# A graph-network kernel in which SyncE fetches some of the gathered tiles row by row, and ScalarE begins the streaming transfers

### Which function is being tuned?

```python
h = relu(layernorm(x))
m = h[src] * (softplus_b05(rbf @ W1 + b1) @ W2 + b2) + (edge_f @ W3 + b3)
x = x + segment_sum(m, dst)                       # message layer
h = relu(layernorm(x))
ef = concat([h[src], h[dst]], -1)
att = relu(ef @ W_lin.T + b_lin)
ex = exp(att - segment_max(att, dst)[dst])
alpha = ex / segment_sum(ex, dst)[dst]
x = x + segment_sum(alpha * ef, dst) @ W_out.T + b_out   # softmax layer
```

### What does the change do?

GpSimd no longer gathers the last tile of 31 message chunks (the odd ones) and of 29 softmax chunks (those whose number leaves 1, 2 or 4 by 5). SyncE fetches each of these tiles with 128 transfers of one row each, whose starting byte is read from a table into a register, 32 registers at a time. VectorE turns the indices of these tables into byte positions beforehand. The consumer waits on a semaphore of its own for the fetched tile. All the streaming transfers that SyncE began are begun by ScalarE, from places within its own sequence of work.

```diff
+ROWS_AT_ONCE = 32
+FETCHED1 = [k for k in range(CHUNKS) if k % 2 and SIZES[k] == K]
+FETCHED2 = [k for k in range(CHUNKS2) if k % 5 in (1, 2, 4) and SIZES2[k] == K2]
...
+def fetch_rows(nc, sp, at, row, table, tile, landed):
+
+    size = tile.shape[1] * 4
+    by_byte = table.bitcast(mybir.dt.uint8).rearrange("n c -> (n c)").unsqueeze(0)
+    for p0 in range(0, P, ROWS_AT_ONCE):
+        _, starts = nc.values_load_multi_w_load_instructions(
+            at[row:row + 1, p0:p0 + ROWS_AT_ONCE], engines=[mybir.EngineType.SP], min_val=0, max_val=(NODES_PAD - 1) * size,
+            skip_runtime_bounds_check_because="an index of an edge is below the number of nodes")
+        for p, start in enumerate(starts, p0):
+            sp.dma_start(tile[p:p + 1, :].bitcast(mybir.dt.uint8), by_byte[:, bass.ds(start, size)]).then_inc(landed, 16)
...
         def _(sp):
+            sp.wait_ge(s.row_at_ready, 2)
+            for i, k in enumerate(FETCHED1):
                 if k >= 2:
-                    sp.wait_ge(s.z_ready, STEP_AT[k - 1])
-                sp.dma_start(rbf[k % 2][:, 0:SIZES[k] * P], d.rbf_t[:, STARTS[k] * P:STARTS[k + 1] * P]).then_inc(s.rbf_in[k % 2], 16)
...
+                    sp.wait_ge(s.msg_ready, GROUP_AT[k - 1])
+                fetch_rows(nc, sp, m.row_at1, i, d.h1_tab, g[k % 2][:, SIZES[k] - 1, :], s.fetched1_in[k % 2])
...
-                for t in range(SIZES[k]):
+                for t in range(SIZES[k] - (k in FETCHED1)):
...
+            def after_scan(k):
+                to_rows(k)
+                store(k)
+                if k + 2 < CHUNKS:
+                    load_edge(k + 2)
+                zero_v(k)
...
+                if n == STEP_AT[k + 1] - 1 and k + 2 < CHUNKS:
+                    load_rbf(k + 2)
                 if n >= LAG and n - LAG == STEP_AT[STEPS[n - LAG][0] + 1] - 1:
-                    to_rows(STEPS[n - LAG][0])
+                    after_scan(STEPS[n - LAG][0])
...
+                if k in FETCHED1 and n + 1 == STEP_AT[k + 1]:
+                    dve.wait_ge(s.fetched1_in[k % 2], 16 * P * len([j for j in FETCHED1 if j <= k and j % 2 == k % 2]))
...
+            for i, k in enumerate(FETCHED2):
+                if k >= G2:
+                    sp.wait_ge(s.q_ready, BLOCKS * (k - G2 + 1))
+                fetch_rows(nc, sp, m.row_at2, i, d.tab2, g[k % G2][:, K2 - 1, :], s.fetched2_in[k % G2])
...
-                for t in range(SIZES2[k]):
+                for t in range(SIZES2[k] - (k in FETCHED2)):
...
+                if k in FETCHED2:
+                    pe.wait_ge(s.fetched2_in[k % G2], 16 * P * by_row)
```

More of the change, by code:

```diff
@@ L118, in tiles_arrived @@
     k, z, _ = STEPS[n]
-    return sum(2 * c for j, y, c in STEPS if y == z and j <= k and j % 2 == k % 2)
+    by_row = [j for j in FETCHED1 if j <= k and j % 2 == k % 2 and STEPS[STEP_AT[j + 1] - 1][1] == z]
+    return sum(2 * c for j, y, c in STEPS if y == z and j <= k and j % 2 == k % 2) - len(by_row)
+def fetch_rows(nc, sp, at, row, table, tile, landed):
[7 more added lines that the diff above has]
+            sp.dma_start(tile[p:p + 1, :].bitcast(mybir.dt.uint8), by_byte[:, bass.ds(start, size)]).then_inc(landed, 16)
 def over_channels(ap, n=C):
@@ L198, in _ @@
             act.dma_start(m.sources[:, :], d.src_rows).then_inc(s.sources_in, 16)
+            act.dma_start(m.row_at1[:, :], d.src_fetched1).then_inc(s.row_at_in, 16)
+            act.dma_start(m.row_at2[:, :], d.src_fetched2).then_inc(s.row_at_in, 16)
             for h in range(2):
@@ L268, in prepare @@
     ch.then_wait(nc.vector.tensor_tensor(m.link[:, :], m.link[:, :], m.same[:, 0:1], ALU.mult))
+    dve.wait_ge(s.row_at_in, 32)
+    for at, size in ((m.row_at1, 4 * C), (m.row_at2, 8 * C)):
+        nc.vector.tensor_scalar(at[:, :], at[:, :], float(size), None, ALU.mult).then_inc(s.row_at_ready, 1)
     dve.wait_ge(s.w_in, 80)
@@ L366, in _ @@
         def _(sp):
-            def load_rbf(k):
+            sp.wait_ge(s.row_at_ready, 2)
+            for i, k in enumerate(FETCHED1):
                 if k >= 2:
-                    sp.wait_ge(s.z_ready, STEP_AT[k - 1])
-                sp.dma_start(rbf[k % 2][:, 0:SIZES[k] * P], d.rbf_t[:, STARTS[k] * P:STARTS[k + 1] * P]).then_inc(s.rbf_in[k % 2], 16)
[L372 to L397, removed]
+                    sp.wait_ge(s.msg_ready, GROUP_AT[k - 1])
+                fetch_rows(nc, sp, m.row_at1, i, d.h1_tab, g[k % 2][:, SIZES[k] - 1, :], s.fetched1_in[k % 2])
             sp.wait_ge(s.rows1_stored, 16 * CHUNKS)
@@ L477, in _, with load_rbf, load_edge, zero_v @@
         def _(act):
+            def load_rbf(k):
+                if k >= 2:
+                    act.wait_ge(s.z_ready, STEP_AT[k - 1])
+                act.dma_start(rbf[k % 2][:, 0:SIZES[k] * P], d.rbf_t[:, STARTS[k] * P:STARTS[k + 1] * P]).then_inc(s.rbf_in[k % 2], 16)
+            def load_edge(k):
+                if k >= 2:
+                    act.wait_ge(s.hw_ready, GROUP_AT[k - 1])
+                act.dma_start(edge[k % 2][:, 0:SIZES[k] // 2 * P],
+                              d.ef_t[:, STARTS[k] // 2 * P:STARTS[k + 1] // 2 * P]).then_inc(s.ef_in[k % 2], 16)
+            def zero_v(k):
+                half = SIZES[k] // 2 * C
+                act.dma_start(v_rows[:, STARTS[k] * C:STARTS[k + 1] * C].rearrange("p (j n) -> p j n", n=half),
+                              zeros[:, 0:half].unsqueeze(1).to_broadcast([P, 2, half])).then_inc(s.v_zeroed, 16)
+            def store(k):
+                act.wait_ge(s.rows1_ready, k + 1)
+                act.dma_start(s1_rows[:, STARTS[k]:STARTS[k + 1], :], rows[:, 0:SIZES[k], :]).then_inc(s.rows1_stored, 16)
+            def after_scan(k):
[4 more added lines that the diff above has]
+                zero_v(k)
             def softplus(n):
@@ L505, in node_starts @@
                 act.dma_start(m.start[:, :], d.cnt_tab[0:NODES_PAD, :].rearrange("(p b) o -> p (b o)", b=NB)).then_inc(s.start_in, 16)
+            for k in range(2):
+                load_rbf(k)
+                load_edge(k)
             nc.scalar.preload_act_table_set("natural_log_exp_and_others")
@@ L519, in _ @@
                 if n == STEP_AT[STEPS[n][0] + 1] - 1:
-                    to_rows(STEPS[n][0])
+                    after_scan(STEPS[n][0])
         @block.vector
@@ L891, in _ @@
         def _(sp):
[L892 to L903, removed]
             sp.dma_start(wb[0:C, :], d.wlin_t[C:2 * C, 0:C]).then_inc(s.wb_in, 16)
@@ L960, in spread_mask, with load_b @@
                     nc.scalar.copy(some(tile, k)[:, :, 1:], same).then_inc(s.mask2_ready, 1)
+            def load_b(k):
+                act.dma_start(vin[:, 0:SIZES2[k], :], v_rows[:, STARTS2[k]:STARTS2[k + 1], :]).then_inc(s.v_in, 16)
             def turn_b(k):
@@ L968, in turn_b @@
                 nc.scalar.copy(full(b_run, k)[:, :, 1:], vin[:, 0:SIZES2[k], :].rearrange("p t c -> p c t")).then_inc(s.vct_ready, 1)
+                if k + 1 < CHUNKS2:
+                    act.wait_ge(s.vct_ready, k + 1)
+                    load_b(k + 1)
             def weights(k, b):
@@ L993, in max_to_rows @@
                 nc.scalar.copy(max_rows[:, 0:SIZES2[k], :], full(mx, k)[:, :, 1:].rearrange("p c t -> p t c")).then_inc(s.max_copied, 1)
+                act.wait_ge(s.max_copied, k + 1)
+                act.dma_start(maxima_rows[:, STARTS2[k]:STARTS2[k + 1], :], max_rows[:, 0:SIZES2[k], :]).then_inc(s.max_stored, 16)
             def num_to_rows(k):
@@ L999, in num_to_rows @@
                 act.sem_inc(s.rows2_ready, 1)
+                act.dma_start(s2_rows[:, STARTS2[k]:STARTS2[k + 1], :], rows[:, 0:SIZES2[k], :]).then_inc(s.rows2_stored, 16)
+            load_b(0)
             act.wait_ge(s.carries_zero, 1)
@@ L1212, in logits @@
                 nc.tensor.matmul(out[:, :, 0:1], m.ident[:, :], highest, start=False, stop=False, skip_group_check=True)
-                pe.wait_ge(s.gather2_in[k % G2], 16 * sum(SIZES2[k % G2:k + 1:G2]))
+                by_row = len([j for j in FETCHED2 if j <= k and j % G2 == k % G2])
+                pe.wait_ge(s.gather2_in[k % G2], 16 * (sum(SIZES2[k % G2:k + 1:G2]) - by_row))
+                if k in FETCHED2:
+                    pe.wait_ge(s.fetched2_in[k % G2], 16 * P * by_row)
                 nc.tensor.matmul(out[:, :, 1:], m.ident[:, :], g[k % G2][:, 0:SIZES2[k], c].rearrange("p t c -> p c t"),
@@ L1370, in __init__ @@
         self.sources_in = sem("sources_in")
+        self.row_at_in = sem("row_at_in")
+        self.row_at_ready = sem("row_at_ready")
+        self.fetched1_in = [sem(f"fetched1_in{q}") for q in range(2)]
+        self.fetched2_in = [sem(f"fetched2_in{q}") for q in range(G2)]
         self.iota_ready = sem("iota_ready")
@@ L1389, with __init__ @@
 class Dram:
-    def __init__(self, nc, x, src, dst_ext, dst_rows, rbf_t, ef_t, W1, b1, W2, b2, W3, b3, wlin_t, b_lin, wout_t, b_out, out):
```

(13 more changed lines are left out.)

### What did one profiled run look like?

The page is one execution under the profiler, slowest core; times in us unless marked ns, Lnnn a source line. Parts: engine busy times, 40 slices in busy tenths (PEclk is TensorE's granted clock), DMA queues, the critical chain, the costliest instruction groups (busy, mean ns, idle before and its releaser), DMA issues. The chain is left out here.

```text
span 4321.3 us, 26539 instructions
## 1 busy us (share of the span) xinstructions
PE 2265.6 (52%) x6940; PEld 1200.3 (28%) x6940; DVE 2703.3 (63%) x4176; ACT 1719.3 (40%) x1950; POOL 3205.1 (74%) x3383
## 2 busy tenths in 40 slices
PE   4766876777777776666623333333333333333345
PEld 2433433443433443344611111111111111111124
DVE  6545454455454544444537787777877778777896
ACT  2222222222222222222215565555655556555572
POOL 5777777777777777777667777777777777777775
PEclk7676566566666556655556566666666666666666
DMA  5454454454454445454124444444444444444452
GB/s 183 153 168 154 153 163 158 153 168 154 153 167 154 153 152 170 153 160 122 55 72 138 165 166 156 149 154 165 166 156 144 159 166 163 156 140 165 159 176 84
DMA packets 180246, 653.36 MB, mean 151 GB/s; under 512 B 62544, under 2 KB 62924, under 8 KB 165503
## 3 DMA queue, kind: packets, MB, share of 16 engines
q1 hardware_dynamic: 71377, 485.49, 31.4%
q0 software_dynamic: 107968, 165.26, 14.9%
q10 hardware_dynamic: 750, 0.91, 0.1%
HBM read 379.26 MB, written 272.16 MB: 151 GB/s over the span
## 5 line engine op out<-in xcount | busy, mean ns | idle before, releaser
L409 POOL DMA_INDIRECT h_src<-h_tab,sources x1612 | 1528.5, 948 | 518.9 <-issue 480.0
L937 POOL DMA_INDIRECT fetched<-tab,sources x1612 | 1523.5, 945 | 491.2 <-issue 491.2
L1214 PE MATMUL zb_ps<-fetched,ident 128*128 128x496 f32 (+7 forms) x440 | 408.1, 1019 | 1061.9 <-DMA fetched<-tab,sources 1061.9
L438 PE MATMUL hw<-w_twice,soft 128*128 128x128 f32 x1612 | 528.9, 427 | 589.1 <-DVE msg L594 589.0
L572 DVE TENSOR_SCALAR zc<-z,b1h 128x512 f32<-128x512 f32 x248 | 161.4, 651 | 856.4 <-PE z L423 854.8
L438 PEld LDWEIGHTS hw<-w_twice,soft 128*128 128x128 f32 x1612 | 384.7, 295 | 956.2 <-issue 931.5
L481 ACT ACTIVATE lg<-zc 128x512 f32<-128x512 f32 x248 | 136.5, 550 | 1246.5 <-DVE zc L572 1245.7
L1087 DVE TENSOR_TENSOR_SCAN units<-mask,zb_ps 128x512 f32<-128x512 f32 (+7 forms) x220 | 255.4, 1161 | 440.9 <-PE zb_ps L1214 425.1
L440 PE MATMUL hw<-w_twice,edge 128*128 128x128 f32 x1612 | 471.2, 392 | 0.0
L973 ACT ACTIVATE wt<-wt 128x496 f32<-128x496 f32 (+7 forms) x220 | 130.9, 595 | 801.5 <-DVE wt L1090 800.8
L1210 PE MATMUL zb_ps<-units,ident 128*128 128x496 f32 (+7 forms) x440 | 309.8, 797 | 245.2 <-DVE pw_ps L1091 239.2
(11 more groups left out here) (214 smaller groups left out, 3358.4 us busy)
## 6 DMA issues: line engine op xcount, KB each, us to landing
rbf<-in_rbf_t SPq DMA_DIRECT2D x62, 1664.0 KB, 9.5
s<-rows SPq DMA_DIRECT2D x48, 1984.0 KB, 7.0
edge<-in_ef_t SPq DMA_DIRECT2D x62, 832.0 KB
v<-zeros SPq DMA_DIRECT2D x62, 832.0 KB
s<-rows SPq DMA_DIRECT2D x62, 832.0 KB, 4.5
vin<-v SPq DMA_DIRECT2D x48, 992.0 KB, 5.0
maxima<-max_rows SPq DMA_DIRECT2D x48, 992.0 KB, 4.5
h_src<-h_tab,sources POOLq DMA_INDIRECT x1612
```

What stands on the lines that cost most here:

```text
L409: nc.gpsimd.indirect_dma_start(g[k % 2][:, t, :], None, d.h1_tab, bass.IndirectOffsetOnAxis(m.sources[:, edge_at:edge_at + 1], 0)).then_in ...
L438: nc.tensor.matmul(out[:, at:at + P], soft[k % 2][:, col:col + P], m.w2_twice[:, :], start=(r == 0), stop=False, skip_group_check=True)
L937: nc.gpsimd.indirect_dma_start(g[k % G2][:, t, :], None, d.tab2, bass.IndirectOffsetOnAxis(m.sources[:, edge_at:edge_at + 1], 0)).then_inc ...
L1214: nc.tensor.matmul(out[:, :, 1:], m.ident[:, :], g[k % G2][:, 0:SIZES2[k], c].rearrange("p t c -> p c t"), start=False, stop=True, skip_gr ...
```

### How fast was the old version?

| | |
|---|---|
| time, median of 3 runs | 4322.94 us (4322.81 to 4323.14) |
| time of the profiled execution, its span | 4323.15 us, 4321.3 us |
| GpSimd busy | 3205.1 us, 74% |
| VectorE busy | 2703.3 us, 63% |
| TensorE busy | 2265.6 us, 52% |
| ScalarE busy | 1719.3 us, 40% |
| HBM traffic | 151 GB/s over the span |

### Did it help?

Run time went down by 1.6%.

The changed kernel takes 4255.16 us (4254.34 to 4255.40, 4 runs) against 4322.88 us (4322.52 to 4323.14, 4 runs): a ratio of 0.9843, 95% interval 0.9832 to 0.9855. It is 67.7 us faster, where 70.9 us were forecast.

The account below looks back on a forecast made before the run. The prediction took GpSimd's rate of starting gathers, about 1.25 us each, to bound both long stages: 4322.9 us less 75 us for 60 gathers, with 4 us given back, is 4252 us, range 4240 to 4440 us.

Parts of the forecast that it names:

- 60 gathers fewer are 60 x 1.25 us less: Both long stages: gathers start about every 1.25 us, so taking 31 + 29 away saves 75 us if SyncE keeps up.
- SyncE keeps up: Both long stages: SyncE fetches 128 rows at 0.48 us, 61 us before register loads, while GpSimd does the other gathers.
- the fit is close: Fetched tile of 61 us just fits 64 us (message stage, little slack) or 63 us (softmax stage, third buffer).
- The price of the other side: Rows at 0.53 us, tile 68 us: SyncE paces message stage, softmax gains nothing, about 4416 us; slower by over 0.2%: 0.33.
- ScalarE can begin the streams: ScalarE, busy for 40%, has room to issue the streams; their loads still start most of a chunk ahead.
- The 4 us given back: Starts and ends of stages: 4 us of the 75 us gain is lost again.

### Why was the prediction right, and which terms were off?

**The main cause: GpSimd's rate of starting gathers sets both long stages, and 60 gathers fewer are 60 x 1.25 us less.** This was forecast, and it is shown. With the 60 gathers skipped and nearly no rows fetched in their place the kernel took 4252.97 us; with all gathers kept and only the streaming transfers moved to ScalarE it took 4326.73 us. The difference is 73.8 us, and the changed kernel, at 4255.16 us, has nearly all of it. It is the start of a gather that is saved and not its traffic: the changed kernel brings the same rows in by SyncE and keeps the gain but for 2.2 us. In its trace the message loop is 37.9 us shorter (31 gathers) and the softmax loop 35.7 us (29 gathers), 1.22 and 1.23 us each. The Trainium skill, in "Perfetto Trace Analysis", section "DMA Instruction — SWDGE (GPSIMD)", says that the profiled end of such an instruction is that of descriptor generation and not of the data's movement. The trace agrees: a softmax gather's instruction took 0.945 us and its data landed 2.6 us after the issue (median of the kernel before), yet one started every 1.25 us.

**That SyncE keeps up was right, but its terms were not.** The forecast sized a fetched tile at 128 x 0.48 = 61 us before register loads, from two transfers with a fixed address that took 0.43 and 0.44 us. With the address in a register, a row took 0.23 us and rows started 0.32 us apart: 128 x 0.32 = 41 us. The loads, which the forecast named but did not price, took 4 x 2.2 = 8.7 us. Some 9 us more are 3.1 us in loads and 5.0 us in transfers that took longer than their median (a load up to 8.1 us, a transfer up to 1.3 us), and pauses between them. The sum is 58.9 us in the message stage, near the forecast 61 by errors that cancel: that was luck. With the loads added, the forecast's 0.48 us a row would have given 61 + 8.7 = 70 us, which does not fit into 64.

**That the fit is close was right.** In the message stage SyncE has the 63.9 us of 51 gathers for each fetched tile. It took 58.9 us and then waited 5.1 us, of which some 2 us pass in any case until the messages of its own last row are formed. So it had about 3 us left. One more instruction in each row, with rows fetched as float32 from positions in elements, used this up: 64.6 us a tile, and the kernel took 4470.69 us, slower than before the change.

**The price of the other side was too low.** The forecast's way to a slower kernel was a fetched tile of 68 us, which would pace the message stage at 68 us where a pair of chunks took 65 us before (31 x 3 = 93 us) and leave the softmax stage with no gain. The kernel with float32 rows tests this sum, and two terms are missing from it. In the message stage a wait of 2.2 us on average between one tile and the next, for the messages of the tile's own rows, comes on top of the tile. By 64.6 us against 65 us nothing would be lost, and by 64.6 + 2.2 us 31 x 1.8 = 56 us; the stage up to the first gather of the node stage took 56.5 us longer than before the change (2090.8 against 2034.3). In the softmax stage not only the gain goes. All 29 tiles lie in the first 48 chunks, and the last seven chunks, 124 gathers or 155 us, have none. The 29 tiles have 48 x 31 - 29 = 1459 gathers to hide behind, 1824 us or 63 us each. With 67.5 us a tile the softmax loop took 2090.5 us, 112.7 us more than in the changed kernel and 77 us more than before the change.

**That ScalarE can begin the streams at next to no cost in the loops was right.** With this part alone the loops took 2019.4 and 2013.8 us, against 2018.6 and 2013.5.

**The 4 us given back were 5.6 us**, most of it at the end of the message stage: from the last message gather to the first of the node stage 19.9 us, against 15.7. The kernel before (first fence) and the changed one (second), in order of time (start us, us):

```profile
2048.69 0.94 POOL L409 DMA_INDIRECT h_src<-h_tab,sources  x1 [0.30 <-issue]
...
2051.74 0.31 DVE L591 TENSOR_TENSOR msg<-h_src,hw 128x128 f32<-128x128 f32 x1 [1.02 <-PE hw L442]
...
2059.96 0.32 SPq L385 DMA_DIRECT2D s<-rows  x1
2063.77 0.48 SPq L680 DMA_DIRECT2D wab<-in_wlin_t  x1
...
2064.41 0.94 POOL L668 DMA_INDIRECT agg<-s,last_i  x1 [14.77 <-POOLq L324]
```

```profile
2011.81 0.94 POOL L404 DMA_INDIRECT h_src<-h_tab,sources  x1 [0.30 <-issue]
...
2016.86 0.31 DVE L620 TENSOR_TENSOR msg<-h_src,hw 128x128 f32<-128x128 f32 x1 [1.84 <-DMA h_src<-h_tab]
...
2025.08 0.33 ACTq L491 DMA_DIRECT2D s<-rows  x1
2025.44 0.45 ACTq L486 DMA_DIRECT2D v<-zeros  x1
2031.12 0.49 SPq L709 DMA_DIRECT2D wab<-in_wlin_t  x1
...
2031.76 0.94 POOL L697 DMA_INDIRECT agg<-s,last_i  x1 [19.01 <-POOLq L345]
```

With the gathers skipped and nearly no rows fetched, the same place:

```profile
2010.07 0.94 POOL L404 DMA_INDIRECT h_src<-h_tab,sources  x1 [0.30 <-issue]
...
2014.38 0.31 DVE L620 TENSOR_TENSOR msg<-h_src,hw 128x128 f32<-128x128 f32 x1 [1.05 <-PE hw L437]
...
2029.28 0.94 POOL L697 DMA_INDIRECT agg<-s,last_i  x1 [18.26 <-POOLq L345]
```

Three things are seen. The zeroing of `v` now follows the last store of rows instead of preceding it, and SyncE's wait at the end of the stage ends with this zeroing (14.8 us, `DMA v<-zeros`). So from the start of that store to the next stage's first transfer 6.0 us pass (2031.12 - 2025.08) and not 3.8. With only the streams moved to ScalarE the whole stretch was 17.9 us: that order cost 2.2 us of the 4.2. Next, the last tile of the last chunk is one that SyncE fetches, so the last gather starts one gather earlier, but the last messages do not come earlier with it: with nearly no rows fetched the stretch is already 19.2 us, 1.3 us more, and the last messages begin 4.31 us behind the last gather (2014.38 - 2010.07) and not 3.05 (2051.74 - 2048.69). So the last of the 31 gathers taken from the message stage saves nothing. Last, in the changed kernel these messages wait 1.84 us for SyncE's last row, where with nearly no rows fetched they wait 1.05 us for TensorE; this goes with the 0.7 us that are left, 19.9 against 19.2.

### What carries over to other kernels?

Where one engine's rate of starting transfers bounds a stage, each transfer handed to an idle queue is worth its whole period (here 1.23 of 1.25 us), as long as the helper's time for its share, and the wait before it may begin again, stay below the time of what is left: here 58.9 us and a wait of some 2 us in 63.9. Size the helper by a measured loop of the very form it will run, register loads and address arithmetic included: one more 33 ns instruction in each of 128 rows put them 0.39 us apart and not 0.32, and turned a gain of 68 us into a loss of 148 (4470.69 - 4322.39). Compare its total with the chunks that really have such tiles, not with the whole stage.

### What was not expected of the hardware?

- A one-row transfer of SyncE with its address in a register took 228 ns (256 bytes) or 225 ns (512 bytes), about half of the 428 to 436 ns of the one-row transfers with a fixed address in the kernel before. The unit is not the reason: fetched as float32, rows took 228 and 225 ns too. Why those with a fixed address took longer was not tried.
- A load of 32 registers took 2.18 us, one of 16 took 1.26 us: an estimate from these two, if the time grows evenly, is 0.34 us and 0.058 us for each register.
- A position in elements of four bytes cost one more instruction of SyncE in every row (33 ns, and 0.39 us from row to row); a position in bytes did not (0.32 us).
- Of the 7,680 row transfers 673 took over 300 ns. In the trace 480 transfers overlap one that ScalarE was beginning, and 137 of these are among the long ones (29%), against 536 of the 7,200 others (7%). So overlap goes with length, but most of the long ones have none. The Trainium skill, in "Perfetto Trace Analysis", section "DMA Instruction — HWDGE (DVE, Sync)", says that two sequencers share the block that generates descriptors (it names DVE and Sync, and adds that which two engines begin such transfers is a matter of policy), and that the profiled time holds the wait for its lock. No run here separates that wait from other causes, so what the long ones waited for stays open.
